# An attention and channel-mix layer on one core: a new order of TensorE's work in the last step, and ftok's transposes ahead of r

## What was changed

In steps 2 to 6 TensorE does ftok's transposes before r of batch t-2, not after it. In the last step TensorE does the transposes of the first half's maxima and of ftok before those of xn2 of batch 6, the first block of PV stands before the last block of the shift, and v of batch 5 moves from before the shift to behind the last PV, between k and r of batch 6. It now writes bank E[2]. gv of batch 5 on VectorE goes between the two halves of the last layer norm, and ys of batch 5 on GpSimd behind the last inverse deviations. On VectorE the fourth maximum moves behind ftok, on ScalarE u of batch 6 between the two halves of the exponentials. wv_g has two tiles in turn, and the tanh of batch 6 has a tile of its own.

```diff
-        wv_g = sb("wv_g", [P, D])
+        wv_g = [sb(f"wv_g{n}", [P, D]) for n in range(2)]
+        th_r_of_6 = sb("th_r_of_6", [P, S])
...
         def v_bank(b):
-            return O[1] if b < LAST - 1 else E[3]
+            return O[1] if b < LAST - 2 else E[b - LAST + 4]
...
-                at_least(pool, pe_v, b)
-                pool.tensor_tensor(wv_g[:], wvT, gates[:, b, 1], ALU.mult).then_inc(pool_wv, 1)
+                at_least(pool, pe_v, b - 1)
+                pool.tensor_tensor(wv_g[b % 2][:], wvT, gates[:, b, 1], ALU.mult).then_inc(pool_wv, 1)
...
-                if is_mixed(t - 2):
+                if is_mixed(t - 2) and t < LAST:
                     gated_wv(t - 2)
...
                 if t == LAST:
+                    gated_wv(LAST - 2)
                     gated_wv(LAST - 1)
-                if t == LAST:
-                    add_mix(LAST - 2)
...
                 if 0 <= t:
                     rstd2_of(t)
+            add_mix(LAST - 2)
             gated_wv(LAST)
             add_mix(LAST - 1)
...
-                if is_mixed(t - 1):
+                if is_mixed(t - 1) and t < LAST:
...
-                    previous_token(t - 1, slice(0, S), C[:], t - 1, range(1) if t < LAST else range(2))
+                    previous_token(t - 1, slice(0, S), C[:], t - 1, range(1))
...
                 if t == LAST:
                     exp_of_half(0)
+                    previous_token(LAST - 1, slice(0, S), C[:], LAST - 1, range(2))
                     exp_of_half(1)
...
                     negated_maxima_of_half(0)
                     max_of(LAST, 2)
+                    shift_row_of_half(0)
+                    gated_ftok(LAST)
                     max_of(LAST, 3)
-                    shift_row_of_half(0)
                     negated_maxima_of_half(1)
-                    gated_ftok(LAST)
                     shift_row_of_half(1)
-                    gated_v(LAST - 2, slice(0, S), v_bank(LAST - 2)[:])
                     mixed_tokens(LAST - 1, LAST - 1, slice(0, S), C[:])
...
             normalize(xn2, LAST, 0, mv2, rstd2, pool_rstd2, 2 * LAST, dve_last_xn2)
+            gated_v(LAST - 2, slice(0, S), v_bank(LAST - 2)[:])
             normalize(xn2, LAST, 1, mv2, rstd2, pool_rstd2, 2 * LAST + 1, dve_last_xn2)
...
             def last_step():
-                h2T_of(LAST - 1)
                 maxima_of_half(0)
                 ftok_of(LAST)
-                v_of(LAST - 2)
-                shift_of_half(0)
+                h2T_of(LAST - 1)
+                shift_of_half(0, range(NT - 1))
+                pe.wait_ge(dve_ftok, LAST + 1)
+                pv_of_half(0, range(1))
+                shift_of_half(0, range(NT - 1, NT))
                 maxima_of_half(1)
-                pe.wait_ge(dve_ftok, LAST + 1)
-                pv_of_half(0, range(NT - 1))
+                pv_of_half(0, range(1, NT - 1))
                 shift_of_half(1)
                 pv_of_half(0, range(NT - 1, NT))
                 pv_of_half(1, range(NT))
                 k_of(LAST - 1)
+                v_of(LAST - 2)
                 r_of(LAST - 1)
...
-                if is_mixed(t - 2):
-                    r_of(t - 2)
                 if 0 <= t:
...
                     each_block(range(NT), lambda j: A[:, blk(j)], lambda j: fT[:, blk(j)], ident[:], pe_ftok, True)
...
+                if is_mixed(t - 2):
+                    r_of(t - 2)
```

More of the change, by code:

```diff
@@ L205, in in_parts, with th_tile @@
             return 0 <= b < LAST - 1
+        def th_tile(n):
+            return th_r if n < LAST - 1 else th_r_of_6 if n < LAST else last_th_r
         def k_bank(b):
@@ L395, in tanh @@
                 act.wait_ge(pe_r, n + 1)
-                if n < LAST:
+                if n < LAST - 1:
                     at_least(act, dve_gv, n)
-                act.activation((th_r if n < LAST else last_th_r)[:, cols], src, ACT.Tanh, scale=0.5).then_inc(act_tanh, 1)
+                act.activation(th_tile(n)[:, cols], src, ACT.Tanh, scale=0.5).then_inc(act_tanh, 1)
             act.wait_ge(pe_cT, 1)
@@ L579, in gated_v @@
                 dve.scalar_tensor_tensor((gv if n < LAST else last_gv)[:, cols],
-                                         (th_r if n < LAST else last_th_r)[:, cols], 1.0, src, ALU.add, ALU.mult).then_inc(dve_gv, 1)
+                                         th_tile(n)[:, cols], 1.0, src, ALU.add, ALU.mult).then_inc(dve_gv, 1)
             dve.wait_ge(x0_in[0], 16)
@@ L828, in v_of @@
                 pe.wait_ge(pool_wv, b + 1)
-                each_block(range(NT), lambda j: v_bank(b)[:, blk(j)], lambda j: kaT[:, blk(j)], wv_g[:], pe_v)
+                each_block(range(NT), lambda j: v_bank(b)[:, blk(j)], lambda j: kaT[:, blk(j)], wv_g[b % 2][:], pe_v)
             def r_of(b):
@@ L855, in maxima_of_half, with shift_of_half @@
                 pe.transpose(O[0][:, 0:P].bitcast(F32R), nmx[:], ident_r[:]).then_inc(pe_nmx, 1)
-            def shift_of_half(h):
+            def shift_of_half(h, blocks_of_keys=range(NT)):
                 pe.wait_ge(dve_nmx_row, LAST + h + 1)
-                for i in range(NT):
+                for i in blocks_of_keys:
                     rows = slice(32 * i, 32 * i + 2 * NT)
@@ L869, in pv_of_half @@
                 if h == 1:
-                    pe.wait_ge(dve_gv, LAST - 1)
+                    pe.wait_ge(dve_gv, LAST - 2)
                 for k in ks:
@@ L993, in last_v @@
                 pe.wait_ge(pool_wv, LAST + 1)
-                each_block(blocks(h), lambda j: O[h][:, blk(j % 2)], lambda j: kaT[:, blk(j)], wv_g[:], pe_v)
+                each_block(blocks(h), lambda j: O[h][:, blk(j % 2)], lambda j: kaT[:, blk(j)], wv_g[LAST % 2][:], pe_v)
             last_h2T(0)
```

## The program it belongs to

```python
mod = (silu(c) @ wmod).reshape(8, 6, 1, 128)
sa, ca, ga, sb, cb, gb = (mod[:, n] for n in range(6))
ga, gb = (sign(g) * max(abs(g), 0.25) for g in (ga, gb))
h = layernorm(x) * (1 + ca) + sa
f = h @ W + b
e = f @ f.T + clip(abs(i - j), 0, 10) * 0.01
x = x + ga * (softmax(e) @ f)
h = layernorm(x) * (1 + cb) + sb
xr = mu_r * h + (1 - mu_r) * h_prev      # h_prev: the token before, zeros for the first
xk = mu_k * h + (1 - mu_k) * h_prev
out = x + gb * sigmoid(xr @ W_r.T) * (square(relu(xk @ W_k.T)) @ W_v.T)
```

## Where the time went without the edit

| | before |
|---|---|
| median of 3 runs | 116.88 us (116.8 to 117.2) |
| the profiled execution: its own time, its span | 116.79 us, 115.0 us |
| PE busy | 108.1 us (94%) |
| DVE, ACT, POOL busy | 95.8, 83.7, 65.2 us |
| granted TensorE clock | 1.0 of full speed |
| chain that ended last, by engine | PE 67%, POOL 12%, issue 9%, DVE 6%, ACT 3% |

### One profiled run, no edit

The page is one execution under the profiler, slowest core; times in us unless marked ns, Lnnn a source line. Parts: engine busy times, 40 slices in busy tenths (PEclk is TensorE's granted clock), DMA queues, the critical chain, the costliest instruction groups (busy, mean ns, idle before and its releaser), DMA issues.

```text
span 115.0 us, 2340 instructions
## 1 busy us (share of the span) xinstructions
PE 108.1 (94%) x701; PEld 88.2 (77%) x701; DVE 95.8 (83%) x337; ACT 83.7 (73%) x172; POOL 65.2 (57%) x135
## 2 busy tenths in 40 slices
PE   4999999998999999999999999999999998899980
PEld 4655669885979598968888798969795986786960
DVE  4796984889997999899997999799886969878672
ACT  3456579658977799679967996799777756843870
POOL 5515068731985188647974698558860688243340
PEclk9999999999999999999999999999999999999999
DMA  2950089400000000030001200030003000320006
GB/s 80 272 152 0 23 338 316 110 0 0 3 0 3 0 6 0 0 87 7 6 0 31 60 0 0 0 97 0 3 0 94 0 6 0 91 64 27 0 0 182
DMA packets 9963, 5.91 MB, mean 51 GB/s; under 512 B 848, under 2 KB 9696, under 8 KB 9952
## 3 DMA queue, kind: packets, MB, share of 16 engines
q1 hardware_dynamic: 9792, 5.65, 16.7%
q10 hardware_dynamic: 160, 0.14, 0.4%
HBM read 3.68 MB, written 2.11 MB: 50 GB/s over the span
## 4 chain that ended last, share of the span: by engine, by line
PE 67%; POOL 12%; issue 9%; DVE 6%; ACT 3%; POOLq 0%; DVEq 0%
PE pv L966 16%; PE scores L906 5%; PE scores L901 5%; PE scores L907 5%; PE bank_a L838 5%; PE pv L767 4%; POOL rstd L272 3%; PE bank_c L767 3%; PE bank_a L765 3%; PE pv L765 2%; POOL xkT_lo L325 2%; PE bank_a L874 2%; PE bank_c L765 2%; PE bank_c L760 2%; PE pv L874 2%
## 5 line engine op out<-in xcount | busy, mean ns | idle before, releaser
L966 PEld LDWEIGHTS pv<-ftok,pT 128*128 128x128 f32 x224 | 26.0, 191 | 4.8 <-issue 4.6
L966 PE MATMUL pv<-ftok,pT 128*128 128x129 f32 x224 | 26.8, 278 | 0.0
L368 ACT ACTIVATE xn<-xs,sh,rstd 128x128 f32<-128x128 f32 x56 | 23.9, 499 | 2.9 <-POOL sh L274 2.9
L625 DVE CUSTOM_DVE_ANT_0 scores<-scores,bias 128x512 f32<-128x512 f32 x32 | 21.2, 717 | 1.8 <-PE scores L907 1.4
L272 POOL TENSOR_TENSOR rstd<-ve,neg_half 128x2 f32<-128x2 f32 (+1 forms) x21 | 16.9, 806 | 1.7
L520 DVE BATCH_NORM_STATS2 st<-xs 128x6 f32<-128x128 f32 x64 | 14.8, 282 | 1.1 <-DMA xs<-in_L_attn_x_dram 0.6
L383 ACT ACTIVATE pT<-scores 128x512 f32<-128x512 f32 x28 | 14.4, 602 | 0.0
L269 POOL TENSOR_SCALAR ve<-mv 128x2 f32<-128x2 f32 (+1 forms) x21 | 4.1, 193 | 17.4 <-DVE mv L526 16.3
L901 PE MATMUL scores<-fT_hi 128*128 128x512 f32 x32 | 12.8, 401 | 0.0
L906 PE MATMUL scores<-fT_hi,fT_lo 128*128 128x512 f32 x32 | 12.7, 397 | 0.0
L907 PE MATMUL scores<-fT_lo,fT_hi 128*128 128x512 f32 x32 | 12.5, 391 | 0.0
(11 more groups left out here) (141 smaller groups left out, 225.2 us busy)
## 6 DMA issues: line engine op xcount, KB each, us to landing
xs<-in_L_attn_x_dram SPq DMA_DIRECT2D x7, 256.0 KB, 5.7
out_dram<-ys SPq DMA_DIRECT2D x7, 256.0 KB, 2.3
gates<-gate_dram SPq DMA_DIRECT2D x1, 896.0 KB, 4.9
xs<-in_L_attn_x_dram SPq DMA_DIRECT2D x2, 128.0 KB, 2.6
wm<-in_L_wmod_dram SPq DMA_DIRECT2D x1, 256.0 KB, 3.2
out_dram<-ys SPq DMA_DIRECT2D x2, 128.0 KB, 2.1
wm<-in_L_wmod_dram ACTq DMA_DIRECT2D x1, 128.0 KB, 2.8
wa<-in_L_attn_W_dram SPq DMA_DIRECT2D x1, 64.0 KB, 2.7
```

The costliest lines, as they stand in the source:

```text
L368: ins = act.activation(dst[:, j], xs[:, b, j], ACT.Identity, scale=rs[:, j:j + 1], bias=sh[:, j:j + 1])
L625: dve.tensor_tensor_reduce(E[i][:], E[i][:], bias[:, (NT - 1 - i) * P:(NT - 1 - i) * P + S], 1.0, LOWEST, ALU.add, ALU.max, mx[:, i:i + 1] ...
L966: mm = pe.matmul(O[h][:, j * (D + 1):(j + 1) * (D + 1)], pT[:, k, blk(2 * h + j)], ftok[:, k], start=(k == 0 and j == 0), stop=(k == NT - ...
```

## On the chip

Slower: a run takes 0.95% more time than it did.

The kernel with the change takes 118.26 us (median of 4 runs, 117.91 to 118.49) against 116.87 us before (4 runs, 116.8 to 117.2). The ratio is 1.0095, with a 95% interval of 1.0056 to 1.0133: slower by about 1.1 us. The two medians alone are 1.39 us apart. A part of that lies outside the span, the time from a core's first instruction to its last: the four spans of the changed kernel are 116.0 to 116.4 us, the profiled one of the kernel before is 115.0 us, so about 1.0 us is inside it.

What follows compares the result with a forecast made beforehand. Ordinary steps were taken as paced by TensorE and ScalarE's u and exponentials, the last step by TensorE, with only 1.21 us of idle time to win. Sum: 116.88 - 0.4 = 116.5 us, range 116.0 to 117.1.

Steps and rivals of the forecast that it cites:

- the transposes of half 1 start 0.3 to 0.4 us sooner: Last step, TensorE's transposes of xn2 behind PV: with v, k and r running without a gap, they start 0.3 to 0.4 us sooner.
- The 0.39 us of idle time that the prediction wanted filled: Last step, TensorE's idle time for the last batch's xn2: 0.39 us, one of three gaps of 1.21 us in all.
- From there the tail is as before: From the start of half 1's transposes in the last step onward: no change.
- The gain of 0.3 to 0.4 us, without the overlap: Last step: half 1's transposes start 0.3 to 0.4 us sooner, so the kernel goes from 116.88 to 116.5 us.
- PV ending 0.8 us sooner: Last step, TensorE: first PV starts about 1.2 us sooner, some is lost to waits, PV ends about 0.8 us sooner.
- 0.4 for the fourth block's maximum and 0.1 for ftok: Last step, after the first PV's earlier start: TensorE waits about 0.4 us for that maximum, moved behind ftok, and 0.1 for ftok.
- Nothing from ftok's transposes ahead of r: Ordinary steps, batches 2 to 6: ftok's transposes end 0.9 us sooner, but gain nothing, at most 0.05 us a step.
- The way to slower by u and gv: Last step: u (1.45 us) delays half 1's PV and gv (0.68 us) lengthens VectorE's chain; 0.5 us later, 117.4 us.

## Looking back

### Why the prediction was wrong

The forecast was 116.5 us, 0.4 us faster; measured were 118.26 us, slower by 1.1 us going by the ratio.

Some names first. k, v and r are TensorE's products of the channel mix, PV its product of the exponentials with ftok, and the shift its subtraction of the maxima; u is ScalarE's part of the mix with the token before, which VectorE needs for xkT and xrT, the operands of k and r. The last batch is done in two halves of 256 tokens, half 0 and half 1. xn2 is its second layer norm, two blocks of 128x128 on VectorE for each half, and TensorE transposes these blocks. ys = xs + gv is an addition on GpSimd, 128x512.

- **The main cause, shown.** The change moves ys of batch 5 on GpSimd to where it runs at the same time as half 1 of xn2 on VectorE, and VectorE's instruction isn't done until GpSimd's is: one block took 1.42 us in place of 0.34, ending 0.09 us after the end of ys. TensorE waited 0.90 us for it. With nothing but a wait that keeps ys behind xn2, the changed kernel took 116.69 us, 0.42% less than the kernel before (interval 0.03 to 0.80%). With nothing but ys moved there in the kernel before, that one slowed by 0.61% (0.18 to 1.04%), with one block of xn2 at 1.28 us, ending 0.08 us after ys. Counted in the traces from batch 7's first score matmul to VectorE's end, the overlap costs 1.11 us in the changed kernel and 0.93 us in the old one. The median spans (first to last instruction of the core) say the same: 116.05 us with the change, 114.85 with the wait added; 115.2 before, 116.2 with only ys moved.

  The Trainium skill, page "SBUF — State Buffer", section "Who interferes with whom", has such a rule: VectorE and GpSimd share one pair of ports to SBUF, a tensor_scalar from SBUF to SBUF can run in a mode that takes the pair, and one of the two engines then blocks for the whole of the other's instruction. The trace agrees with the block: VectorE's ended with GpSimd's instruction, both times. That the ports are what it waited for is the page's account; no run here shows it. The same section says that whichever issues first gets the pair; by the records VectorE started 0.06 us before ys in the changed kernel (106.98 against 107.04), ys 0.07 us before VectorE with only ys moved (108.18 against 108.25), and VectorE was the one that waited in both. So in these two traces the order of the recorded starts doesn't tell who waits.

- **The step that failed: "the transposes of half 1 start 0.3 to 0.4 us sooner".** In the changed kernel they start 15.14 us behind batch 7's first score matmul, where they started 14.39 us behind it before: 0.75 us later. TensorE had no idle time ahead of them before, and 0.90 us with the change. The 0.39 us of idle time that the prediction wanted filled lay ahead of half 0's transposes, and it was filled: these start 12.74 us behind the score matmul without a wait, before 13.01. The new wait came one half later. The prediction followed the waits between the engines and priced every instruction at its length in the old profile, xn2's two blocks among them: 0.60 us, measured 1.83. It took GpSimd's ys for free, since nothing waits for it before gv of batch 6. It was free as to waits, and it cost a microsecond through what it overlapped. In its old place it overlapped other instructions of VectorE, xkT and xrT of batch 6, which it didn't lengthen (0.74 us each). The prediction did name gv ahead of xn2 as a danger, but only for gv's own 0.68 us, at 117.4 us; what gv releases on GpSimd was not looked at.

- **"From there the tail is as before": right.** From half 1's transposes to VectorE's end it is 4.85 us before, 4.90 us with the change and 4.83 us with ys held back.

- **The gain of 0.3 to 0.4 us, without the overlap: there, partly by luck.** With ys held back half 1's transposes start 14.10 us behind the first score matmul, 0.29 us sooner than before, and xn2 is in time for them. The kernel as a whole was then 0.42% faster, or 0.5 us (0.35 us in the median span), and I had forecast 0.4. Two errors cancel in the 0.29: k, the work behind PV, started 0.62 us sooner where I had 0.8, and from k to these transposes it took 0.32 us longer (3.68 before, 4.00 with ys held back) where v's 0.89 us less the filled 0.39 would give 0.5.

- **PV ending 0.8 us sooner: the direction right, the size 0.2 too large, and made up of other terms.** The row for the first PV in the changed kernel:

  ```profile
  98.78 0.68 PE L879 MATMUL bank_a<-ftok,pT 128*128 128x129 f32 x4 [0.62 <-ACT pT L429]
  ```

  It starts 1.33 us sooner (5.06 us behind the first score matmul, before 6.39), where I had 1.2, though TensorE waited 0.62 us there for the first exponential and not for ftok, as I had it. The part that was mis-sized lies behind it: from the first PV to k TensorE took 5.03 us in place of 4.32, so 0.71 us were given back, where I had put 0.4 for the fourth block's maximum and 0.1 for ftok. No wait for that maximum shows. One block of the shift and the transposes of the second half's maxima now fall in that stretch; how the 0.71 us divide stays open.

- **Nothing from ftok's transposes ahead of r: right.** That part alone gave a ratio of 0.9978 (0.9941 to 1.0015). VectorE's wait for ftok went from 2.6 us to none in the profile, but its wait for u before xkT grew from 1.1 to 3.5 us with this part alone, and to 4.6 us in the whole change. That the step is paced by TensorE and by ScalarE's u and exponentials fits this, and is argued and not tested.

- **The way to slower by u and gv: it hardly came.** u took its 1.44 us between the two halves' exponentials, and PV still ended sooner. ScalarE then had no idle time ahead of the second half's exponentials, which started 0.54 us behind the start of their shift (100.88, 101.42), before 0.42 us (101.40, 101.82); by these rows I estimate that u cost about 0.1 us. gv ahead of xn2 cost nothing of itself: VectorE had waited 0.61 us for GpSimd's rstd there. With gv put behind xn2, which also keeps ys behind it, the kernel took 117.94 us, ratio 1.0023 (0.9989 to 1.0057): its median span was 0.45 us longer than with gv ahead and a wait for ys. The trace shows 0.29 us of that: gv then stands ahead of the last batch's xkT, and TensorE waits 0.22 us for it.

### What to carry to other kernels

Before moving work on GpSimd, look at what VectorE does in the stretch where it will land, and not only at who waits for whom: an instruction that nothing waits for can still hold up another engine. The sign in a profile is an instruction that takes far longer than others of its form and ends together with one of the other engine; look for it where an engine's busy time grows and its work doesn't. The cure can be one wait on the engine that has time: here it turned 1.1 us lost into 0.5 us won. And where execution times scatter, put each execution's span beside its time: the cost of moving ys was 1.0 us in the spans, and 0.7 us by the ratio of times.

### What was not expected of the hardware

- A VectorE tensor_scalar on 128x128 float32, SBUF to SBUF, took 1.42 and 1.28 us beside a GpSimd tensor_tensor of 1.27 us, against 0.34 us alone. GpSimd's instruction wasn't lengthened in either case (1.28 us in its old place).
- VectorE's scalar_tensor_tensor with one operand in PSUM was not affected: xkT and xrT of 128x256 took 0.48 us beside ys with ys held back, and those of 128x512 took 0.74 us beside it in the kernel before.
- VectorE's last tensor_tensor, with both operands in SBUF, overlapped the end of a GpSimd add by 0.28 us in the kernel with gv behind xn2 (GpSimd's from 110.75 to 112.03, VectorE's from 111.75) and took 0.55 us where it takes 0.42 us elsewhere. This was seen once, and isn't tested further.
- The device time less the span had mostly one of two sizes with the same kernel on the same chip: 1.7 to 1.9 us in 16 of 31 executions of the kernel before, and 2.4 to 2.9 us in 13. Nothing here shows what makes the difference.
